# Two convolutions and two mixed 1x1 products: 32-row tiles on TensorE, x read in place with a step of four

**Trace summary.** The page is one execution under the profiler, slowest core; times in us unless marked ns, Lnnn a source line. Parts: engine busy times, 40 slices in busy tenths (PEclk is TensorE's granted clock), DMA queues, the critical chain, the costliest instruction groups (busy, mean ns, idle before and its releaser), DMA issues.

```text
span 707.2 us, 27842 instructions
## 1 busy us (share of the span) xinstructions
PE 642.4 (91%) x12676; PEld 308.5 (44%) x12676; DVE 544.8 (77%) x845; ACT 552.4 (78%) x673; POOL 18.0 (3%) x66
## 2 busy tenths in 40 slices
PE   3346578999999999999999999999999999999996
PEld 2116233444444444444454444444444444444442
DVE  5862764898888888888887888888888888787841
ACT  3433435888888888988998888888888888999676
POOL 0000000000000000000000000000000000000000
PEclk9999977999999999999999999999999999999999
DMA  8566332456465565566666555555555666444412
GB/s 344 173 98 108 81 95 68 127 164 170 139 182 163 175 175 165 171 180 182 181 176 178 131 164 163 158 169 166 173 171 165 178 181 181 121 121 121 122 62 120
DMA packets 48773, 108.92 MB, mean 154 GB/s; under 512 B 5520, under 2 KB 38544, under 8 KB 40464
## 3 DMA queue, kind: packets, MB, share of 16 engines
q1 hardware_dynamic: 48656, 107.14, 53.7%
HBM read 37.92 MB, written 33.55 MB: 101 GB/s over the span
## 4 chain that ended last, share of the span: by engine, by line
PE 55%; DVE 21%; ACT 12%; DMA 7%; SPq 3%; issue 1%; ACTq 0%; DVEq 0%
PE bank L612 31%; DVE x_half L405 9%; PE bank L627 8%; PE bank L682 8%; ACT x_half L296 7%; DMA conv_in<-x_half 6%; PE bank L667 5%; DVE mix_in L412 4%; DVE conv_in L412 3%; SPq L237 3%; ACT mix_in L309 2%; ACT y_out L316 1%; DVE mats L467 1%; PE bank L730 1%; DMA x_in<-in_x 1%
## 5 line engine op out<-in xcount | busy, mean ns | idle before, releaser
L612 PE MATMUL bank<-conv_in,toep_half 128*32 128x512 f16 x6144 | 363.9, 385 | 11.6 <-DMA conv_in<-x_half 7.9
L612 PEld LDWEIGHTS bank<-conv_in,toep_half 128*32 128x32 f16 x6144 | 163.7, 97 | 197.0 <-issue 36.0
L412 DVE SCALAR_TENSOR_TENSOR mix_in<-bank,mix_in 128x512 f16<-128x512 f32 x256 | 174.1, 688 | 85.1 <-ACT mix_in L309 84.9
L309 ACT ACTIVATE mix_in<-bank 128x512 f16<-128x512 f32 x256 | 149.7, 599 | 103.6 <-PE bank L612 59.6
L296 ACT ACTIVATE x_half<-x_in,scale 128x512 f16<-128x512 f32 x128 | 175.9, 1382 | 5.0 <-DVE scale L400 4.1
L405 DVE SCALAR_TENSOR_TENSOR x_half<-x_in,scale,x_half 128x512 f16<-128x512 f32 x128 | 179.2, 1401 | 0.1
L316 ACT ACTIVATE y_out<-bank,bias,y_scale 128x512 f32<-128x512 f32 x128 | 167.5, 1542 | 1.7
L412 DVE SCALAR_TENSOR_TENSOR conv_in<-bank,conv_in 128x512 f16<-128x512 f32 x128 | 82.4, 686 | 35.0 <-ACT conv_in L309 35.0
L627 PE MATMUL bank<-conv_in,toep_half 64*32 64x512 f16 x3072 | 95.5, 378 | 0.0
L667 PE MATMUL bank<-mix_in,mats 128*32 128x512 f16 x1536 | 88.5, 379 | 3.2 <-DVE mix_in L412 3.2
L682 PE MATMUL bank<-mix_in,mats 128*32 128x512 f16 x1536 | 89.0, 379 | 0.0
(11 more groups left out here) (122 smaller groups left out, 130.6 us busy)
## 6 DMA issues: line engine op xcount, KB each, us to landing
x_in<-in_x SPq DMA_DIRECT2D x32, 1024.0 KB, 8.7
conv_in<-x_half SPq DMA_DIRECT2D x256, 128.0 KB, 3.6
out<-y_out SPq DMA_DIRECT2D x32, 1024.0 KB, 5.7
toep<-in_toep SPq DMA_DIRECT2D x2, 768.0 KB, 8.3
experts<-in_experts SPq DMA_DIRECT2D x2, 512.0 KB, 10.7
expert_rows<-in_expert_rows SPq DMA_DIRECT2D x2, 512.0 KB, 11.3
y_out<-rows_high SPq DMA_DIRECT2D x16, 64.0 KB
y_out<-rows_low SPq DMA_DIRECT2D x16, 64.0 KB
```

The lines of the kernel that those rows point to most:

```text
L309: nc.scalar.activation(dst, bank[:], ACT.Copy, scale=DOWN).then_inc(high[k], 1)
L412: nc.vector.scalar_tensor_tensor(half(LO), bank[:], DOWN, half(HI), ALU.mult, ALU.subtract).then_inc(split[k], 1)
L612: last = nc.tensor.matmul(CONV[q][CG * g:CG * (g + 1), :], toep_half[l][:, w, g, m, CG * q:CG * (q + 1)], of[:, g, x, m:m + N], start=star ...
```

**Timings so far.**

| what | value |
|---|---|
| time, median of 3 runs | 709.9 us |
| time of the profiled execution | 709.1 us |
| its span, as the profile has it | 707.2 us |
| TensorE matmuls, busy | 642.4 us, 91% |
| VectorE, busy | 544.8 us, 77% |
| ScalarE, busy | 552.4 us, 78% |
| DMA, 16 engines, share of the dynamic queue | 53.7% |
| share of the chain that ended last: PE / DVE / ACT / DMA | 55% / 21% / 12% / 7% |
| granted TensorE clock, mean | 0.986 |

**Reference program.**

```python
# x: (32, 128, 2048) f32, cond: (32, 128)
def conv_layer(x, c, weight, c_weight, bias):          # weight (128, 32, 9)
    out = lax.conv_general_dilated(x, weight, (1,), [(4, 4)],
              dimension_numbers=('NCH', 'OIH', 'NCH'), feature_group_count=4)
    return out + einsum('nd,od->no', c, c_weight)[:, :, None] + bias[None, :, None]

def mix_layer(x, e, W0, b0, W1, b1, W2, b2, weight, bias_k):   # weight (8, 128, 128, 1)
    h = gelu(gelu(e @ W0 + b0) @ W1 + b1)
    att = softmax(h @ W2 + b2)                          # (32, 8)
    agg_w = einsum('bk,koi->boi', att, weight[..., 0])  # one 128x128 matrix per batch element
    return einsum('boi,bih->boh', agg_w, x) + (att @ bias_k)[:, :, None]

x = x + conv_layer(x, cond_128, ...L0...)
x = x + mix_layer(x, cond_128, ...L1...)
x = x + conv_layer(x, cond_128, ...L2...)
x = x + mix_layer(x, cond_128, ...L3...)
```

**Change tried.**

- x is no longer moved on the chip: ScalarE and VectorE write the halves of a whole element in one instruction each, in the order of positions, with four zeros at either end. The first convolution reads it with a step of four.
- A convolution keeps the 32 channels of a group on 32 rows, and the four phases of the output on the 128 columns. Its nine taps and four phases make twelve shifts. For six of them all four phases have a tap: one matmul of 32 rows x 128 columns. The other six are paired in three steps of four matmuls of 32 rows x 32 columns. With three passes that is 18 + 36 matmuls for a group, 216 for a convolution.
- The intermediate of a convolution has group on the bank and phase on the rows, so a mix reads phase q from row block q, and sums the four groups: 48 matmuls of 32 rows x 128 columns. The matrices have to stand in all four row blocks: 12 DMAs for four elements and a layer copy them (`turned`).
- The four row blocks of the array go through their own sequences of matmuls, interleaved, each three steps behind the one above.
- The preparation is rewritten too: taps are loaded as they are (no Toeplitz form), the matrices are made from full 128-row products, the first convolution of element 0 runs ahead of the rest of the preparation, and the matrices of both mixes are made before turn 1.

```diff
-MOVES = 2 * G
-HALF_ROWS = P // 2
-PAIRS = ((0, 2), (1, 3))
-ORDER = (0, 2, 1, 3)
-TERMS = 4
-HALF_COLUMNS = 16
+EDGE = K // 2
+SHIFTS = K + PH - 1
+WHOLE = range(PH - 1, K)
+PACKED = 3
+SKEW = 3
+CHUNK = 4
+WAIT = 2
+PIECES = G * (PH - 1)
+JR = 8
+J = P // JR
...
-        toep_half = [sb(f"toep_half{l}", [P, 2, G, REACH, P], F16) for l in range(2)]
...
+        taps_half = [sb(f"taps_half{l}", [P, 2, SHIFTS, P], F16) for l in range(2)]
...
+        turned = [sb(f"turned{l}", [P, 2, CHUNK, G, 2, P], F16) for l in range(2)]
...
-        x_half = [sb(f"x_half{s}", [P, PH, 2, N], F16) for s in range(2)]
-        conv0_in = [sb(f"conv0_in{s}", [P, G, 2, N + 2], F16) for s in range(2)]
-        mix0_in = sb("mix0_in", [P, PH, 2, N], F16)
-        conv1_in = sb("conv1_in", [P, G, 2, N + 2], F16)
-        mix1_in = sb("mix1_in", [P, PH, 2, N], F16)
-        by_tap = mix1_in[:].rearrange("p q h n -> p (q h n)").bitcast(BF16)
-        toep_abs = [by_tap[:, G * REACH * P * l:G * REACH * P * (l + 1)].rearrange("p (g m c) -> p g m c", g=G, m=REACH)
-                    for l in range(2)]
-        experts_abs = [by_tap[:, 2 * G * REACH * P:], sb("experts_abs1", [P, NE * P], BF16)[:]]
+        x_half = [sb(f"x_half{s}", [P, 2, L + 2 * EDGE], F16) for s in range(2)]
+        mix_in = [sb(f"mix{l}_in", [P, G, 2, N], F16) for l in range(2)]
+        conv1_in = sb("conv1_in", [P, 2, PH, N + 2], F16)
...
-            def move_x(b):
-                s = b % 2
-                if b >= 2:
-                    sp.wait_ge(product[0], PH * (b - 1))
-                for ph in range(2):
-                    sp.wait_ge(x_split, PH * b + 2 * ph + 2)
-                    for g in range(G):
-                        sp.dma_start(conv0_in[s][64 * ph:64 * (ph + 1), g, :, 1:N + 1],
-                                     x_half[s][CG * g:CG * (g + 1), 2 * ph:2 * ph + 2]).then_inc(x_moved[s], 16)
...
+            def turn(l, chunk, piece):
+
+                g, q = divmod(piece, PH - 1)
+                q += q >= g
+                first = CHUNK * chunk
+                sp.dma_start(turned[l][CG * q:CG * (q + 1), chunk % 2, :, g],
+                             mats[l][CG * g:CG * (g + 1), first:first + CHUNK]).then_inc(turned_loaded[l][chunk % 2], 16)
...
+            for l in range(2):
+                sp.wait_ge(mats_split, J // 2 * (l + 1))
+                for piece in range(PIECES):
+                    turn(l, 0, piece)
             for i in range(TURNS):
                 if i + XB < NB:
                     load_x(i + XB)
-                if i + 1 < NB:
-                    move_x(i + 1)
+                chunk, at = i // CHUNK + 1, i % CHUNK
+                if at >= WAIT and chunk < NB // CHUNK:
+                    if chunk >= 2:
+                        sp.wait_ge(product[1], PH * CHUNK * (chunk - 1))
+                        sp.wait_ge(product[3], PH * CHUNK * (chunk - 1))
+                    each = PIECES // (CHUNK - WAIT)
+                    for l in range(2):
+                        for piece in range(each * (at - WAIT), each * (at - WAIT + 1)):
+                            turn(l, chunk, piece)
...
-            def high_x(b, q):
+            def high_x(b):
                 s = b % 2
-                if q == 0:
-                    act.wait_ge(x_scale_ready, b + 1)
-                    if b >= 2:
-                        act.wait_ge(x_moved[s], 16 * MOVES * (b // 2))
-                nc.scalar.activation(x_half[s][:, q, HI, :], x_in[b % XB][:].rearrange("c (n p) -> c p n", p=PH)[:, q, :],
-                                     ACT.Copy, scale=scale[:, b:b + 1]).then_inc(x_high, 1)
-
-            def high_mats(l, jj):
-                for r in range(4):
-                    act.wait_ge(mats_product, 4 * (2 * l + jj) + r + 1)
-                    at = 32 * r + HALF_COLUMNS * jj
-                    nc.scalar.activation(mats[l][:, :, HI, at:at + HALF_COLUMNS],
-                                         MIX[r][:].rearrange("p (j b) -> p b j", b=NB), ACT.Copy,
-                                         scale=-1 / ATT_UP).then_inc(mats_high, 1)
+                act.wait_ge(x_scale_ready, b + 1)
+                if b >= 2:
+                    act.wait_ge(product[0], G * (b - 1))
+                nc.scalar.activation(x_half[s][:, HI, EDGE:EDGE + L], x_in[b % XB][:], ACT.Copy, scale=scale[:, b:b + 1]
+                                     ).then_inc(x_high, 1)
...
+            def high_taps(l):
+
+                act.wait_ge(wscale_ready, (1, 3)[l])
+                for q in range(PH):
+                    last = nc.scalar.activation(taps_half[l][:, HI, q:q + K, CG * q:CG * (q + 1)], taps[l][:], ACT.Copy,
+                                                scale=wscale[:, 2 * l:2 * l + 1])
+                last.then_inc(taps_high, 1)
...
-            def low_x(b, q):
-                s = b % 2
-                dve.wait_ge(x_high, PH * b + q + 1)
-                nc.vector.scalar_tensor_tensor(x_half[s][:, q, LO, :],
-                                               x_in[b % XB][:].rearrange("c (n p) -> c p n", p=PH)[:, q, :],
-                                               scale[:, b:b + 1], x_half[s][:, q, HI, :], ALU.mult, ALU.subtract
-                                               ).then_inc(x_split, 1)
+            def low_x(b):
+                dve.wait_ge(x_high, b + 1)
+                half = x_half[b % 2][:, :, EDGE:EDGE + L]
+                nc.vector.scalar_tensor_tensor(half[:, LO], x_in[b % XB][:], scale[:, b:b + 1], half[:, HI],
+                                               ALU.mult, ALU.subtract).then_inc(x_split, 1)
...
+            def mix(l, b, q):
+
+                rows = slice(CG * q, CG * (q + 1))
+                chunk = b // CHUNK
+                pe.wait_ge(split[2 * l], G * (b + 1))
+                if b % CHUNK == 0:
+                    pe.wait_ge(turned_loaded[l][chunk % 2], 16 * PIECES * (chunk // 2 + 1))
+                if l == 0 and b >= 2:
+                    pe.wait_ge(y_ready, PH * (b - 2) + q + 1)
+                if l == 1 and b + 1 < NB:
+                    pe.wait_ge(split[1], PH * (b + 1) + q + 1)
+                if l == 1 and b + 1 == NB:
+                    pe.wait_ge(y_ready, PH * (b - 1) + q + 1)
+                for g in range(G):
+                    by = mats[l][rows, b] if g == q else turned[l][rows, chunk % 2, b % CHUNK, g]
+                    for n, (w, x) in enumerate(PASSES):
+                        first, final = g == 0 and n == 0, g == G - 1 and n == len(PASSES) - 1
+                        last = nc.tensor.matmul(MIX[q][:], by[:, w, :], mix_in[l][rows, g, x, :], start=first, stop=final,
+                                                tile_position=(CG * q, 0))
+                        if final:
+                            last.then_inc(product[2 * l + 1], 1)
+                        yield
...
+            def conv(l, b, g):
+
+                rows = slice(CG * g, CG * (g + 1))
+
+                def moved(x, shift):
+                    if l == 0:
+                        return x_half[b % 2][rows, x, shift:shift + PH * (N - 1) + 1:PH]
+                    return conv1_in[rows, x, shift % PH, shift // PH:shift // PH + N]
+
+                def whole(shift, n, first, final):
+                    w, x = PASSES[n]
+                    last = nc.tensor.matmul(CONV[g][:], taps_half[l][rows, w, shift, :], moved(x, shift), start=first, stop=final,
+                                            tile_position=(CG * g, 0))
+                    if final:
+                        last.then_inc(product[2 * l], 1)
+
+                def parts(early, n, first, final):
+
+                    w, x = PASSES[n]
+                    for q in range(PH):
+                        shift = early if q <= early else early + K
+                        cols = slice(CG * q, CG * (q + 1))
+                        last = nc.tensor.matmul(CONV[g][cols, :], taps_half[l][rows, w, shift, cols], moved(x, shift),
+                                                start=first, stop=final, tile_position=(CG * g, CG * q))
+                    if final:
+                        last.then_inc(product[2 * l], 1)
+
                 if l == 0:
-                    pe.wait_ge(x_moved[b % 2], 16 * MOVES * (b // 2 + 1))
+                    pe.wait_ge(x_split, b + 1)
+                    if b >= 2:
+                        pe.wait_ge(split[2], G * (b - 2) + g + 1)
...
+                    pe.wait_ge(split[1], PH * (b + 1))
                     if b + 1 < NB:
...
+                        pe.wait_ge(split[0], G * (b + 1) + g + 1)
                     else:
...
+                        pe.wait_ge(split[2], G * (b - 1) + g + 1)
+                whole_steps = [(shift, n) for shift in WHOLE for n in range(len(PASSES))]
+                before = SKEW * (G - 1 - g)
+                for at, (shift, n) in enumerate(whole_steps[:before]):
+                    whole(shift, n, at == 0, False)
+                    yield
+                for early in range(PACKED):
```

(178 more changed lines are left out.)

501 lines of the change are left out of this document (156 added, 345 removed).

**Estimate beforehand.** TensorE was taken to bound the loop. From 710 us, 27 saved over some 30 turns and 23 in the start gave 660, or near 645 with 32x32 slots at 0.225 us; 655 was taken, 8 in 10 between 630 and 695.

**Outcome.** The kernel takes 964.4 us after the change (median of four runs, 963.4 to 968.2) and 710.0 us before: a ratio of 1.36, 95% interval 1.355 to 1.365. It is 254 us slower. The profiled execution has a span of 962.7 us, its mean granted clock is 0.95 of full speed.

A forecast was written before the change was run, and what follows sets the result against it.

The forecast's parts named there:

- TensorE bounds the loop, 84 slots before and 78 after, 0.225 us each: Loop: a turn falls from 18.9 us to 17.5 at the same pace, 18.0 as priced; some 30 turns save 27 us.
- The way to the other side: First convolution: step of four or sixteen streams halve the pace of 27 slots, 6 us a turn, near 850 us; slower: 0.13.
- 10 ns for a matmul, so sixteen fit in a slot: Convolutions' 32x32 matmuls: 64 short ones took 0.65 us before, so sixteen fit a slot; those 18 slots get 0.25 us each.
- The start gets 23 us shorter: Preparation: convolution 0 ahead, both matrix sets before turn 1 and smaller loads end turn 1 near 95 us instead of 118.
- the sum: Whole kernel: 710 - 27 (loop) - 23 (start) = 660 us; near 645 with the 32x32 slots at 0.225 us; 655 taken.
- What ScalarE and VectorE gain: Halves of x: 4 x 1.4 us an element each falls to less than half; neither engine bounds a turn, so only room.

**Why the prediction was wrong.**

**The cause of the slowdown is the step of four in the first convolution's moving operand.** It halves the pace of TensorE while it is read. The forecast was 655 us, between 630 and 695; measured were 964.4 us, 254 more than before. With that step replaced by a step of one, and no other difference, the kernel took 788.9 us: 175.5 of the 254 us. (The variants with another step, and the one with fewer matmuls, compute something else and serve the timing alone.) Reading every second element gave 788.9 us as well, and the same step put into one mix of the old kernel took its 48 matmuls from 2.8 to 5.65 us and the kernel from 710 to 789 us. So it is neither the 32-row tiles nor the sixteen streams nor the tile `x_half`, but 8 bytes from one f16 element to the next. Nor is it the clock: in the loop it was granted in full, 1.00, before and after.

Step by step:

- **"TensorE bounds the loop, 84 slots before and 78 after, 0.225 us each": the count was right, the pace was the term that failed.** A slot, or step, is one matmul on each part of the array side by side. With the step of four and the small tiles both taken away, 78 steps took 16.86 us, 0.216 us each, and the kernel 670 us. The prediction took the pace from contiguous operands for all 78, though nothing in the trace of before showed a stepped one. In the changed kernel a turn takes 26.3 us.
- **The way to the other side was named, and priced too low.** The prediction gave "the step of four, or sixteen streams at once, halve the pace of 27 slots, 6 us a turn, 850 us" as its strongest rival and left it outside its range. The halving came as named: 0.45 to 0.48 us a step. But the four row blocks go through their matmuls three steps apart, in one queue, so a step goes at the pace of its slowest block: 27 + 9 = 36 steps hold at least one slow matmul. 9 x 0.48 + 27 x 0.45 + 9 x 0.25 + 33 x 0.216 is 26 us, the turn that the timeline shows most often. The nine extra steps are read from the timeline; no run without the offset was made. That is 26.3 us a turn against the 24 that the rival gives (18 + 6), and the rest of the way from 850 to 964 us lies in the start and the end, below.
- **"10 ns for a matmul, so sixteen fit in a slot": right for a burst, wrong for a stream.** The row of before was a burst of 64. The nine steps of small matmuls in convolution 1 did take 2.30 us, the 0.25 us a step that was forecast. But with the step gone the turn was still 20.93 us instead of 17.5: TensorE stopped for 1.5 to 3.4 us at places 126 matmuls or a multiple of that apart, each with a 16 KB instruction packet landing. These stops were 2.4 us a turn, and behind some of them the granted clock fell to 0.50 (the 1.2 GHz level) for 3.4 to 6.9 us. With 312 instead of 528 matmuls in as many steps the stops were gone and the kernel took 670 instead of 789 us. In the changed kernel itself this does not show (0.9 us of such waits of TensorE in 300 us), and the likely reason is that its slow steps leave the instructions time to arrive.
- **"The start gets 23 us shorter": it got 36 us longer, counted to the first output of element 1.** Turn 1 was forecast to end at 95 us. It ended at 140, and in the old kernel at 118. The largest part is an operand order again: the matrices are written to places 512 bytes apart, 2.66 and 2.78 us for an instruction that took 0.60 and 0.68 us. Written in the old order they took 0.60 and 0.69 us, turn 1 ended at 115 us, earlier than in the old kernel, and the kernel took 939.5 us. The copying of the matrices had no wait of its own there. Of the 36 us, 21 are the later end of turn 1. The other 15 lie behind it, where the turns go at the slow pace: 44 us instead of 29 to the first output of element 1. Why turn 1 would still end at 115 and not at 95 was not taken apart. Two things that the sum left out are known. With a step of one turn 1 ended at 129 instead of 140 us. And the sum had no term for the clock: up to that output its mean was 0.80 instead of 0.94, with 75 instead of 17 us at 0.50, in and behind stretches in which TensorE waits for the preparation and for evacuations.
- **The end was not in the sum.** From the first output of element 29 to the last instruction it takes 42 us instead of 30. In the last turns four rows of matmuls each wait for an evacuation of VectorE, and start 2.3 to 3.0 us apart, at 930.7, 933.1, 935.4 and 938.4 us. The clock falls there too, from 935.2 to 942.1 us and again at 952.3 us, and a matmul takes 0.63 instead of 0.38 us; the mean of this end is 0.80, in the old kernel 0.96. The end was 41.4 to 43.0 us in every variant of the new kernel whose step was changed, so it belongs to the structure and not to the step.
- **What ScalarE and VectorE gain was right and worth nothing.** 2.0 and 2.4 us for the halves of an element instead of 5.5 and 5.6 us. They did not bound a turn before, as the prediction said, and bound it less after. That the cheap writing is bought with a dear reading shows in the run that writes by phase again: 4.2 and 3.9 us on those engines, yet 842 instead of 964 us. But 842 us is still 19% more than the old kernel's time: no variant that computes what the reference does was faster than the old kernel.

The Trainium skill has a rule that bears on the step: its page "SBUF — State Buffer", in the section on the DMA port swizzle, says that accesses go by lines of 16 bytes, that two hits in a line are enough for full bandwidth, and that one can stride by 8 bf16 elements, which are as wide as f16, for free. By that rule the step of four would have been free and the forecast kept its pace. The runs here differ: with two elements in 16 bytes TensorE took 625 instead of 379 ns for a matmul, with four in 16 bytes (a step of two) nothing was lost. The measurement decides.

On the stops, the Trainium skill, page "Runtime: NRT & Kernel Launch", section "Instruction fetch mechanics", says that instructions are fetched in blocks of 16 KiB, each of 256 instructions, and that crossing into the next is mostly hidden. The size agrees: 126 matmuls with their weight loads are 252 instructions, and the packets are 16,384 bytes. That it is hidden does not hold for the kernel with a step of one, which stopped for 2.4 us a turn.

**What to carry to other kernels.**

Price a layout at the reader as well as at the writer: for an f16 operand that TensorE reads many times, elements 4 bytes apart cost nothing here and elements 8 bytes apart halved the pace (6 bytes were not tried). Paying at the writer instead, 8.1 us a turn instead of 4.4 on two engines, was worth 122 us, though it put them on the path. Where row blocks of the array run interleaved in one queue, the slowest block sets the pace of each step, and by the timeline a phase offset between them spreads a slow product over its neighbours. Small tiles cost instructions: before four of 32x32 replace one of 32x128, count the matmuls of a turn and not only its steps. And look at the granted clock of the start and the end by themselves: the loop's 1.00 says nothing of them.

**What the runs showed of the hardware.**

- TensorE's moving operand in f16: 379 ns for a matmul of 512 columns (side by side with others) with neighbouring elements, 398 to 419 ns with a step of one or two in the kernels that had the stops and the slower clock behind them, 625 ns with a step of four. For whole stretches of 36 matmuls it was 2.13 and 4.24 us. It was the same for tiles of 32x32, 32x128 and 128x32 (2.77 and 5.65 us for 48).
- With a step of four the granted clock made no difference. At 0.50 a matmul took 629 ns without a step (from 131 to 134 us) and 626 with it (from 48 to 51 us); at 1.00 it took 379 and 625. A whole stepped convolution, alone on the engine, took 16.7 us at a mean clock of 0.80 and 16.8 at 0.97.
- The supply of instructions can bound TensorE: at 528 matmuls, each with its weight load, in a turn of 78 steps, the engine stopped for up to 3.4 us, waiting for no semaphore that the profile shows, at fixed places of the program. At 312 matmuls in a turn of 16.86 us it never did. The granted clock of three 100 us windows was 0.98, 0.95 and 0.95 with the stops, and 1.00 without them.
- Writing f16 to places 512 bytes apart from a bank read in order took ScalarE 2.66 us and VectorE 2.78 us for 128x512. Writing 16 neighbours at a time and reading the bank with a step of 32 took 0.60 and 0.69 us.
